# The first layer's main product in 64x64 parts of the array, with new loads and a new order of the work around it

### What does this kernel compute?

```python
def _L0_conv_ref(A, P1, P3, gamma, beta, ...):
    A1 = jnp.einsum('noi,bint->bont', P1, A)
    A3 = jnp.einsum('noi,bin->bon', P3, A.mean(-1))
    x = jax.nn.relu(A1 + 0.1 * A3[..., None])
    mean = x.mean(axis=(0, 2, 3), keepdims=True)
    var = x.var(axis=(0, 2, 3), keepdims=True)
    xn = (x - mean) * jax.lax.rsqrt(var + BN_EPS)
    return xn * gamma[None, :, None, None] + beta[None, :, None, None]
...
def _gn(v, G=32, eps=1e-05):
    g = v.reshape(B_, H_, W_, G, C_ // G)
    m = jnp.mean(g, axis=(1, 2, 4), keepdims=True)
    s = jnp.var(g, axis=(1, 2, 4), keepdims=True)
    return ((g - m) / jnp.sqrt(s + eps)).reshape(v.shape)
...
x = x + _L0_conv_ref(_gn(x), P1, P3, gamma, beta, 32, 64, 32)
x = x + _L1_conv_ref(_gn(x), ...)     # dense layers of 64x64 with silu, and a product per channel
x = x + _L2_conv_ref(_gn(x), ...)     # three taps along one axis, sums over rows and columns
x = x + _L3_conv_ref(_gn(x), ...)     # depthwise 3x3, 5x5, 7x7 with gates, a global context, layer norm
```

### What was edited?

- The main product uses 64x64 matrices: two 32x32 blocks of P1 on the diagonal, without the zeros of the other half. A matmul reads 64 partitions and writes 64, with 256 columns as before; sixteen per chunk instead of eight, four of them on different quadrants of the array in turn. The output's layout in PSUM changes with it (columns of even and odd number on different partitions), and the core's own images are loaded a second time in that layout as XOWN (1 MB).
- P1 and P3 are stored apart, 0.5 MB each, P1 ahead of the second chunk; the first chunk is loaded in two halves; the scaling of P3 by GpSimd is gone (it is in a constant).
- The constant part CTC is added on TensorE (four matmuls more in `row_factors`), and ACT copies CTB from PSUM, which DVE did before. `row_factors` has sixteen small matmuls instead of eight, and stands behind `layer0` of its own chunk instead of ahead of it.
- ACT's relu and squares of R take 2048 elements in one piece, but for the last chunk; `layer0` waits for the whole of the relu.
- The order of the first chunks is new on every engine: DVE scales chunk 0 before it reduces the sums of chunk 1.

```diff
--- before.py
+++ after.py
-WARM = 8
+WARM = 12
...
-        P13 = sb("P13", [P, 2, WB, P])
+        P1 = sb("P1", [P, WB, 2 * H])
+        P3 = sb("P3", [P, WB, 2 * H])
+        XOWN = sb("XOWN", [P, CHUNK])
...
-            load_x(0)
+            for part in range(2):
+                half = slice(CHUNK // 2 * part, CHUNK // 2 * (part + 1))
+                sp.dma_start(X[:, 0, half], xall[0][:, half]).then_inc(sem("x_loaded0"), 16)
+            sp.dma_start(P1[:, :, :], p1).then_inc(sem("p_loaded"), 16)
             load_x(1)
+            sp.dma_start(P3[:, :, :], p3).then_inc(sem("p3_loaded"), 16)
             sp.dma_start(BATCH1[:, :], batch1).then_inc(sem("b1_loaded"), 16)
-            sp.dma_start(P13[:, :, :, :], p13).then_inc(sem("p_loaded"), 16)
             for ch in range(2, NCH):
                 load_x(ch)
+            sp.dma_start(XOWN[:, :], xown).then_inc(sem("xown_loaded"), 16)
             sp.dma_start(KC[:, :, :], consts).then_inc(sem("kc_loaded"), 16)
...
-            pool.wait_ge(sem("p_loaded"), 16)
-            nc.gpsimd.tensor_scalar(P13[:, 1, :, :], P13[:, 1, :, :], 0.1 / C, None, ALU.mult).then_inc(sem("p3_ready"), 1)
...
-            def relu(ch, u):
-                n = 2 * ch + u
-                act.wait_ge(sem("relu_mm"), n + 1)
+            def relu(ch):
+                act.wait_ge(sem("relu_mm"), ch + 1)
                 if ch > 0:
-                    act.wait_ge(sem("relu_sq"), n - 1)
-                nc.scalar.activation(R[:, 1024 * u:1024 * (u + 1)], unit(2 + u), ACT.Relu,
-                                     accum_out=xs[:, 0, n:n + 1]).then_inc(sem("relu_done"), 1)
-
-            def relu_squares(ch, u):
-                n = 2 * ch + u
-                if n < 2 * NCH - 1:
-                    act.wait_ge(sem("relu_done"), n + 1)
-                else:
-                    act.wait_ge(sem("last_relu"), 1)
-                if n > 0:
-                    act.wait_ge(sem("relu_sq"), n)
-                nc.scalar.activation(JUNK[:, :], R[:, 1024 * u:1024 * (u + 1)], ACT.Square,
+                    act.wait_ge(sem("relu_sq"), ch)
+                nc.scalar.activation(R[:, :], ps[:, 4:8, :].rearrange("p a n -> p (a n)"), ACT.Relu,
+                                     accum_out=xs[:, 0, ch:ch + 1]).then_inc(sem("relu_done"), 1)
+
+            def last_relu():
+                act.wait_ge(sem("relu_mm"), NCH)
+                act.wait_ge(sem("relu_sq"), NCH - 1)
+                nc.scalar.activation(R[:, 0:1024], unit(2), ACT.Relu,
+                                     accum_out=xs[:, 0, NCH - 1:NCH]).then_inc(sem("relu_done"), 1)
+
+            def last_squares(u):
+                act.wait_ge(*((sem("last_relu"), 1) if u else (sem("relu_done"), NCH)))
+                act.wait_ge(sem("relu_sq"), NCH - 1 + u)
+                n = NCH - 1 + u
+                nc.scalar.activation(JUNK[:, 0:1024], R[:, 1024 * u:1024 * (u + 1)], ACT.Square,
                                      accum_out=xs[:, 1, n:n + 1]).then_inc(sem("relu_sq"), 1)
 
+            def copy_rows(ch):
+                act.wait_ge(sem("ct_mm"), ch + 1)
+                if ch >= 2:
+                    act.wait_ge(sem("relu_mm"), ch - 1)
+                nc.scalar.activation(CTB[:, ch % 2, :], ps[:, 2 + (ch + 1) % 2, 256:512], ACT.Copy
+                                     ).then_inc(sem("ctb_ready"), 1)
+
+            def relu_squares(ch):
+                act.wait_ge(sem("relu_done"), ch + 1)
+                if ch > 0:
+                    act.wait_ge(sem("relu_sq"), ch)
+                nc.scalar.activation(JUNK[:, :], R[:, :], ACT.Square, accum_out=xs[:, 1, ch:ch + 1]).then_inc(sem("relu_sq"), 1)
+
             squares(0)
-            squares(1)
+            act.wait_ge(sem("ctc_mm"), 1)
+            nc.scalar.activation(CTC[:, :], ps[:, 4, 0:2 * P], ACT.Copy).then_inc(sem("ctc_ready"), 1)
             mean_squares(0)
             deviations(0)
-            act.wait_ge(sem("ctc_mm"), 1)
-            nc.scalar.activation(CTC[:, :], ps[:, 4, 0:2 * P], ACT.Copy).then_inc(sem("ctc_ready"), 1)
+            squares(1)
+            squares(2)
             mean_squares(1)
             deviations(1)
-            squares(2)
+            copy_rows(0)
+            relu(0)
             squares(3)
             mean_squares(2)
             deviations(2)
-            for ch in range(NCH):
-                if 0 < ch < NCH - 2:
+            relu_squares(0)
+            for ch in range(1, NCH - 1):
+                copy_rows(ch)
+                if ch + 2 < NCH:
                     mean_squares(ch + 2)
-                if ch > 0:
-                    relu_squares(ch - 1, 0)
-                if 0 < ch < NCH - 2:
+                if ch + 3 < NCH:
+                    squares(ch + 3)
+                relu(ch)
+                if ch + 2 < NCH:
                     deviations(ch + 2)
-                if 0 < ch < NCH - 3:
-                    squares(ch + 3)
-                if ch > 0:
-                    relu_squares(ch - 1, 1)
-                relu(ch, 0)
-                if ch < NCH - 1:
-                    relu(ch, 1)
-
-            relu_squares(NCH - 1, 0)
-            relu_squares(NCH - 1, 1)
+                relu_squares(ch)
+            copy_rows(NCH - 1)
+            last_relu()
+            last_squares(0)
+            last_squares(1)
...
             def means(ch):
+                if ch >= 1:
+                    dve.wait_ge(sem("ctb_ready"), ch)
                 STT(MEAN0[:, ch % 2, :], mean_sq(ch)[:, 0, :], -1.0,
...
-            def factors0(ch):
-                dve.wait_ge(sem("ct_mm"), ch + 1)
-                if ch == 0:
-                    dve.wait_ge(sem("ctc_ready"), 1)
-                if ch >= 2:
-                    dve.wait_ge(sem("relu_mm"), 2 * (ch - 1))
-                TT(CTB[:, ch % 2, :], ps[:, 2 + (ch + 1) % 2, 256:512], CTC[:, :], ALU.add).then_inc(sem("ctb_ready"), 1)
-
-
-            dve.wait_ge(sem("x_loaded0"), 16)
+            dve.wait_ge(*loaded(0))
             TT(SQ[:, 0, CHUNK // 2:CHUNK], X[:, 0, CHUNK // 2:CHUNK], X[:, 0, CHUNK // 2:CHUNK], ALU.mult
                ).then_inc(sem("first_squared"), 1)
             pairs(0)
             variances(0)
             clamp(0)
-            pairs(1)
             scaled_rows(0)
             means(0)
+            mean_sums(0)
+            pairs(1)
+            column_sums(0)
+            normalised_sums(0)
+            dve.wait_ge(sem("b1_loaded"), 16)
+            both_channels(0)
             variances(1)
             clamp(1)
-            dve.wait_ge(sem("b1_loaded"), 16)
-            for ch in range(NCH + 1):
-
-                filling = ch == 1
-                if ch > 0:
-                    if ch + 1 < NCH and not filling:
-                        pairs(ch + 1)
-                    if ch == 2:
-                        factors0(ch - 1)
-                    if ch < NCH:
-                        scaled_rows(ch)
-                    if ch != 2:
-                        factors0(ch - 1)
-                    if ch < NCH:
-                        means(ch)
-                    if filling:
-                        both_channels(ch - 1)
-                        pairs(ch + 1)
-                        mean_sums(ch)
-                        column_sums(ch)
-                    if ch + 1 < NCH:
-                        variances(ch + 1)
-                        clamp(ch + 1)
-                    if not filling:
-                        both_channels(ch - 1)
-                if ch < NCH:
-                    if not filling:
-                        mean_sums(ch)
-                        column_sums(ch)
-                    normalised_sums(ch)
+            for ch in range(1, NCH):
+                if ch + 1 < NCH:
+                    pairs(ch + 1)
+                scaled_rows(ch)
+                means(ch)
+                if ch + 1 < NCH:
+                    variances(ch + 1)
+                    clamp(ch + 1)
+                mean_sums(ch)
+                column_sums(ch)
+                normalised_sums(ch)
+                both_channels(ch)
...
-            OV = XV(NCH - 1).rearrange("p b k c -> p k b c")
+            OV = XOWN[:, :].rearrange("p (k b c) -> p k b c", k=WB, b=XCH)
...
+            pair = [slice(2 * H * r, 2 * H * (r + 1)) for r in range(2)]
+
             def layer0(ch):
                 pe.wait_ge(sem("a_ready"), ch + 1)
-                for k in range(WB):
-                    if ch >= 1 and k % 4 == 0:
-                        pe.wait_ge(sem("relu_done"), 2 * ch - 1 + k // 4)
-                    last = mm(ps[:, 4 + k // 2, 256 * (k % 2):256 * (k % 2 + 1)], P13[:, 0, k, :], A(ch)[:, :, k, :],
-                              k % 2 == 0, False)
+                if ch >= 1:
+                    pe.wait_ge(sem("relu_done"), ch)
+                for k in range(0, WB, 2):
+                    for r in range(2):
+                        for e in range(2):
```

(128 more changed lines are left out.)

3 lines of the change are left out of this document (1 added, 2 removed).

### What did one profiled run look like?

The page is one execution under the profiler, slowest core; times in us unless marked ns, Lnnn a source line. Parts: engine busy times, 40 slices in busy tenths (PEclk is TensorE's granted clock), DMA queues, the critical chain, the costliest instruction groups (busy, mean ns, idle before and its releaser), DMA issues.

```text
span 256.0 us, 5693 instructions; the slowest of 8 cores (250.0 to 256.0 us)
## 1 busy us (share of the span) xinstructions
PE 209.8 (82%) x2174; PEld 131.6 (51%) x2174; DVE 158.4 (62%) x271; ACT 134.5 (53%) x210; POOL 29.7 (12%) x26
## 2 busy tenths in 40 slices
PE   5587989999988256778596699798789999959992
PEld 5236566666766153252251235543369999934330
DVE  1239798888994566613535882976792356994233
ACT  2427087668766783808518303022589999211343
POOL 0040220271000000000000000000900000010023
PEclk9997999999999959989859779999999999988999
DMA  6995423930000000000009930000002960000013
GB/s 173 288 330 215 165 63 114 336 133 0 4 0 4 0 0 0 0 5 0 3 5 287 376 160 0 0 0 0 0 5 54 348 262 3 0 0 0 3 41 124
DMA packets 3338, 22.39 MB, mean 87 GB/s; under 512 B 496, under 2 KB 752, under 8 KB 1520
## 3 DMA queue, kind: packets, MB, share of 16 engines
q1 hardware_dynamic: 3312, 22.03, 24.8%
HBM read 20.98 MB, written 1.05 MB: 86 GB/s over the span
## 4 chain that ended last, share of the span: by engine, by line
PE 58%; DVE 16%; issue 10%; ACT 9%; DMA 3%; POOL 1%; DVEq 1%; ACTq 0%; POOLq 0%
PE ps L988 58%; ACT WORK L446 4%; DMA WORK<-xall 3%; DVE WORK L767 2%; DVE CSUM L631 1%; ACT R L390 1%; DVE WORK L601 1%; DVE st L741 1%; DVE sums L806 1%; ACT R L441 1%; POOL gm L329 1%; DVE XBS L799 1%; ACT JUNK L401 1%; DVE WORK L895 1%; ACT XBS L452 1%
## 5 line engine op out<-in xcount | busy, mean ns | idle before, releaser
L988 PE MATMUL ps<-WORK,WT 64*64 64x512 f32 (+1 forms) x224 | 42.9, 664 | 9.8 <-DVE WORK L767 3.7
L446 ACT ACTIVATE WORK<-ps,BC 128x1024 f32<-128x1024 f32 x24 | 25.9, 1112 | 34.4 <-PE ps L988 34.4
L988 PE MATMUL ps<-BANDS 128*64 128x128 f32 x576 | 34.7, 279 | 1.4 <-ACT BANDS L507 1.2
L988 PEld LDWEIGHTS ps<-BANDS 128*64 128x64 f32 x576 | 33.6, 178 | 3.1 <-issue 2.8
L988 PE MATMUL ps<-WORK,P 128*128 128x256 f32 x128 | 31.2, 399 | 3.0 <-ACT R L390 1.6
L988 PEld LDWEIGHTS ps<-WORK,P 128*128 128x128 f32 x128 | 24.8, 199 | 9.2 <-issue 5.8
L988 PEld LDWEIGHTS ps<-WORK,WT 64*64 64x64 f32 (+1 forms) x224 | 12.7, 153 | 31.4 <-issue 30.9
L390 ACT ACTIVATE R<-ps 128x1024 f32<-128x1024 f32 x15 | 15.2, 1020 | 12.3 <-PE ps L988 12.3
L988 PE MATMUL ps<-WORK,SHARE 128*32 128x256 f32 x256 | 19.0, 444 | 2.0 <-DMA WORK<-xall 2.0
L522 ACT ACTIVATE BANDS<-ps 64x512 f32<-64x512 f32 x32 | 19.2, 600 | 0.3
L601 DVE TENSOR_TENSOR WORK<-WORK,R 128x2048 f32<-128x2048 f32 x8 | 18.3, 2283 | 0.0
(11 more groups left out here) (143 smaller groups left out, 292.4 us busy)
## 6 DMA issues: line engine op xcount, KB each, us to landing
WORK<-xall SPq DMA_DIRECT2D x8, 1024.0 KB, 6.4
BANDS<-band SPq DMA_DIRECT2D x1, 3072.0 KB, 17.7
BANDS<-band SPq DMA_DIRECT2D x1, 2560.0 KB, 10.8
BANDS<-band SPq DMA_DIRECT2D x1, 2048.0 KB, 9.6
BANDS<-band SPq DMA_DIRECT2D x1, 1536.0 KB, 8.9
WT<-wmats SPq DMA_DIRECT2D x1, 1344.0 KB, 10.0
P<-p SPq DMA_DIRECT2D x1, 1024.0 KB, 12.8
out<-WORK SPq DMA_DIRECT2D x4, 256.0 KB, 2.1
```

What stands on the lines that cost most here:

```text
L446: nc.scalar.activation(dst, unit(unit_of(job, s)), ACT.Silu, bias=BC[:, bias:bias + 1]).then_inc(out_of(job, s)[0], 1)
L988: return nc.tensor.matmul(o, lhsT, rhs, start=start, stop=stop)
```

### How long did it take before?

| | |
|---|---|
| time, median of 3 runs | 258.34 us (257.65 to 259.77) |
| profiled execution, its own time and span | 257.55 us, 256.0 us (core 6, slowest of 8) |
| spans of the cores | 250.0 to 256.0 us |
| busy over the span: PE, DVE, ACT, POOL | 209.8, 158.4, 134.5, 29.7 us |
| first block, on PE: main product / sums / added rows / means / row factors, 8 chunks each | 31.2 / 19.0 / 9.3 / 6.0 / 5.2 us |
| first block, on DVE: scaled rows / column sums / copy and sum into CTB, x8 | 18.3 / 18.2 / 3.4 us |
| first block, on ACT: relu of 1024 x15 / squares of R of 1024 x16 / squares of x of 2048 x3 | 15.2 / 16.9 / 5.6 us |
| landing of x chunk 0, first matmul of the sums | 7.88, 8.02 us |
| starts of the main product, chunks 0 to 4 and 7 | 20.53, 34.06, 42.36, 50.40, 58.44, 79.11 us |

### What was predicted before the run?

TensorE was taken to set the pace in the first 84 us. From 258.3 us, 3.5 us off the chunk periods and 4.5 us off the start gave 250.3 us, put at 251.0 for misjudged handovers, range 247.0 to 256.0.

### Did it help?

Slower: a run takes 4.4% more time than it did.

The kernel became slower: 270.0 us, the median of 5 runs (266.26 to 271.86), against 257.65 us (256.68 to 259.77, 5 runs). The ratio is 1.0435, with a 95% interval of 1.0368 to 1.0502. The profiled execution took 266.26 us; its slowest core is core 0 with a span of 264.7 us, and its cores lie between 259.0 and 264.7 us. That of before had 250.0 to 256.0 us.

A forecast was written before the change was run, and what follows sets the result against it.

The forecast's parts named there:

- The main product falls from 3.69 to 1.95 to 2.2 us: Steady chunk on TensorE: sixteen 256-column matmuls in 64x64 parts take 1.95 to 2.2 us, removing about 1.6 us per chunk.
- A loop through the PSUM banks takes 7.3 us: Steady chunk: product 2.0, row factors 0.9, ACT 1.9, relu 2.1, handovers 0.4 us; period 8.04 to about 7.3 us.
- The last chunks, already at 6.5 to 7.4 us, hardly gain: End of the chunk stage: the last chunks' periods, already 6.5 to 7.4 us, hardly shrink.
- The 13.5 us from the first to the second product lose 2 us: Start of the chunk stage: the 13.5 us between first and second main product, full of TensorE work, lose 2 us.
- Chunk 0 starts some 2.6 us earlier: Start: chunk 0, scaled at 18.10 us after the pair sums of chunk 1, can now begin at about 15.5 us.
- Row factors grow by 0.3 us: TensorE in each chunk: row factors, 0.65 us before, grow by some 0.3 us.
- The clock drops in the stage, and the time ends at 260 us: Chunk stage: TensorE's waits lower its clock, the loop takes 8.5 us, time 260 us; slower by over 1% given 0.05.

### Why was the prediction wrong?

The forecast was 251.0 us, within 247 to 256; the time was 270.0 us. **The main cause of the loss is the new order of the work at both ends of the chunk stage, where TensorE stands idle in waits and then runs at half clock; it costs more than the quicker product saves.** Here "product" is the first layer's main product of one chunk, the first to the eighth. By the medians over the cores the chunks end at 87.7 instead of 80.3 us: 5.2 us more from the first to the third product (26.8 against 21.6), 2.8 us more in the last two chunks (14.0 against 11.2), 0.9 us less between them. With TensorE's order mended at both ends and 16 filler matmuls in idle gaps, all else as changed, the kernel took 257.4 us, a ratio to the kernel before of 0.9977 (0.993 to 1.0024). With the same moves at the start, the row factors ahead of the product from chunk 2 on, and no fillers, it took 261.1 us, a ratio of 1.0159, with the first and the seventh product still slowed on all cores. So the loss is explained, but the gain that was forecast did not come even then: with order and fillers the chunks ended at 79.7 us, 0.6 us sooner than before the change.

- *The main product falls from 3.69 to 1.95 to 2.2 us.* Right: 1.96 us. With the matrices padded with zero rows to 128x64 it took 3.67 us again. The Trainium skill's page "TensorEngine Tiling (Array Packing)", section "Key Properties", says that different tiles load weights and multiply in parallel; by that page, this case's trace agrees, with sixteen products of 64x64 in about half the time of the padded ones.
- *A loop through the PSUM banks takes 7.3 us, so the period goes from 8.04 to 7.3 us, which gives 3 to 4 us.* The period was right: 7.35 us. That its sum came out is in part luck: TensorE's part took 3.75 us, since the means' matmuls stand in it (forecast 2.9 us), ACT's part ahead of relu 1.5 us (1.9), relu 2.0 us (2.1). That the product is in the loop is shown: 1.71 us more of product gave 1.71 us more of period. The gain was sized too high: only three periods shrank, from the third to the sixth product, together by 2.1 us. And it is not the only loop. With row factors and copy put ahead of the product the period was 7.45 us, held by a second one through DVE's column sums and variances.
- *The last chunks, already at 6.5 to 7.4 us, hardly gain.* This step failed, and the reading with it. Their two periods were 6.2 and 6.5 us, shorter than the 7.3 us of the loop that had just been summed up, and that loop does not need the sums that end in the tail. It took 7.35 us there as well, and 9.0 us where the seventh product was slowed. With the row factors ahead of the product the last period was 6.05 us on the cores at full clock.
- *The 13.5 us from the first to the second product lose 2 us.* This step failed by most. It grew from 13.3 to 17.9 us. The forecast took it as full of TensorE's work and did not follow the new order: the sums of squares of chunk 1 stand behind the first product, DVE's column sums and variances behind those, the row factors behind the variances, and the sums of chunk 3 behind relu and ACT's squares, ahead of the second product. Moving three pieces of TensorE's order made the stretch 10.8 us and the time 262.6 us, though the first product then started 1.4 us later.
- *Chunk 0 starts some 2.6 us earlier.* It was scaled at 14.6 us on core 0 (forecast 15.5), but the first product starts only 0.7 us earlier by the medians (17.2 against 17.8 us). The forecast read the slowest core of before, whose first product was at 20.5 us, while six of the eight had it at 16.6 to 17.9 us.
- *Row factors grow by 0.3 us.* They went from 0.65 to 0.63 + 0.65 us, twice that growth.
- *The clock drops in the stage, and the time ends at 260 us: held for unlikely.* The place was wrong and the risk too small. In the steady stretch the granted clock stayed at 1.00. It fell to between 0.50 and 0.79 over the slowed ones of the first and the last two products, after waits of 2.3 to 3.6 us: the lower level alone (1.2 GHz, half of 2.4), or a mix of both levels, and products of 2.4 to 3.7 us instead of 1.96. The first was slowed on all 8 cores (5 before), at least one of the last two on 7 (none before). With 41 filler matmuls at the start and in the tail all of these took 1.96 us, the chunks ended 3.2 us sooner and the time was 263.25 us. The page "TensorE: Matmul & The Clock Gate" of the Trainium skill, Part 1, section "What's actually happening", says that throttled is the default state and activity releases it. By that page, the trace of the run with fillers agrees. In the run with padded matrices, where a product takes 3.67 us at full clock and the waits for relu in the tail are still 2.3 us, the clock fell in the tail all the same.

What stays open: the dense blocks took 1.4 us more in the profiled run with no change of theirs (96.9 against 95.5 us), the end some tenths, and the median time rose by 12.3 us where the profiled one rose by 8.7 us, the profiled execution of the changed kernel being the fastest of its five. These blocks have half-clock stretches in both kernels, in different places on each core. That they shift with the moment at which the chunks end is only argued.

### What carries over to other kernels?

A product made twice as fast gives what the next loop leaves of it: write down the loop for each phase, and check it against the phase's present period, above all where other work runs out and the pipeline drains. A new order at the start must be followed engine by engine to the second turn, since a piece that is free in the steady state (sums for a later chunk) becomes a wait for another engine there. Where a faster TensorE is left waiting between short stretches of work, price the next product at half clock as well.

### What was not expected of the hardware?

In the last chunks TensorE waited 2.28 us for relu in each period of 7.35 us, and on 7 of 8 cores the clock fell in at least one of the last two products, not in the same one on each core; before the change, with waits of 0.5 to 0.7 us in these chunks, it fell on none. 8 matmuls of 128 columns in each of these waits, and 2 ahead of the added rows, kept it up in these products on every core.
